# Routing weights of a mixture of experts: a selector matmul per step, or broadcast loads from device memory

### Which function is being tuned?

```python
probs = softmax(t @ gate_w.T)                    # t: [2048, 256], gate_w: [16, 256]
topv, topi = top_k(probs, 6)
topv = topv / sum(topv)
cw = zeros((T, 16)).at[arange(T)[:, None], topi].add(topv)
g = einsum('td,eid->eti', t, eg_w)
u = einsum('td,eid->eti', t, eu_w)
hh = silu(g) * u
routed = einsum('eti,edi,te->td', hh, ed_w, cw)
shared = silu(t @ sg_w.T) * (t @ su_w.T) @ sd_w.T
out = x + routed + shared
```

### Which lines change?

Shared blocks are laid first instead of last, so they are steps 0 to 2 of every group in the first body; the last body then multiplies by a weight in all its steps. The selector, its matmul and the PSUM bank go, and with them the high and low rows of `cwT`: it is now 16 rows of float32. SyncE stores each group's `cwT` to a tensor in device memory, and for each of the 88 weighted steps loads one or two expert rows of 512 weights, broadcast over partitions, in two DMAs (128 x 512 float32 together) to one of four buffers in SBUF. `hid` reads that buffer in place of the bank. The SyncE program of the five bodies is unrolled, and loads `raw_m` after the fifth step of each body, once more than before.

```diff
-WT = 2 * KD * P + D + P
-WSPLIT = WT - P
-SELP = 2 * E
+WT = 2 * KD * P + D
+RING = 4
+            weight = [sb(f"weight{r}", [P, N], at=third) for r in range(RING)]
...
-        def shared(s, last):
-            return last and s % JB >= JB - SHARED
+        FIRST = G * (JB - SHARED)
+        def shared(s, first):
+            return first and s % JB < SHARED
...
-            with sp.Fori(1, BODIES) as i:
-                sp.wait_ge(wm_ready, i * JB)
-                sp.dma_start(raw_m[:], w_moe[i]).then_inc(ld_moe, 16)
+            def load_weights(i, s):
+                g, ct = s // JB, JB * i + s % JB - SHARED
+                k = weighed(i, s, i == 0)
+                slot = k % RING
+                if k >= RING:
+                    sp.wait_ge(hid_ready, k - RING + 1)
+                else:
+                    sp.wait_ge(wo_added, 2 * G * PAIRS)
+                e = ct * P // I
+                edge = min((e + 1) * I - ct * P, P)
+                cut = edge if edge < P else P // 2
+                for lo, hi, owner in ((0, cut, e), (cut, P, e if edge == P else e + 1)):
+                    sp.dma_start(weight[slot][lo:hi, :], rows_bcast(cw_dram[owner, group_of(g)], hi - lo)).then_inc(ld_weight[slot], 16)
+
+            for i in range(BODIES):
+                for s in range(MSTEPS):
+                    if i == 0 and s % JB == 0:
+                        sp.wait_ge(cwT_ready, s // JB + 1)
+                        sp.dma_start(cw_dram[:, group_of(s // JB)], cwT[:, group_of(s // JB)]).then_inc(cw_stored, 16)
+                        sp.wait_ge(cw_stored, 16 * (s // JB + 1))
+                    if not shared(s, i == 0):
+                        load_weights(i, s)
+                    if s == JB - 1:
+                        sp.wait_ge(wm_ready, JB * (i + 1))
+                        sp.dma_start(raw_m[:], w_moe[i + 1]).then_inc(ld_moe, 16)
...
-            def weigh(i, s, first, last=False):
+            def finish(i, s, first):
                 g, j, par = s // JB, s % JB, s % 2
                 n = MSTEPS * i + s
-                if first and j == 0 and g:
-                    down(n - 1, JB - 1, 1 - par)
-                if first and j == 0:
-                    pe.wait_ge(cwT_ready, g + 1)
-                if not shared(s, last):
-                    if not first or s >= 1:
-                        pe.wait_ge(hid_ready, weighed(i, s, last))
-                    nc.tensor.matmul(CW_PS[:], wm[0][j][0:SELP, WSPLIT:WT], cwT[:, group_of(g)],
-                                     start=True, stop=True).then_inc(c_done, 1)
-                if not first or j >= 1:
+                if not first or s >= 1:
                     if j == 1 and (not first or g >= 1):
                         pe.wait_ge(acc_added, G * i + g)
                     down(n - 1, (j - 1) % JB, 1 - par)
...
-                if not shared(s, last):
+                if not shared(s, first):
                     dve.wait_ge(gated_ready, n + 1)
-                    dve.wait_ge(c_done, weighed(i, s, last) + 1)
-                    nc.vector.tensor_tensor(hid[:, par, :], CW_PS[:], gated[:, par, :], ALU.mult).then_inc(hid_ready, 1)
+                    dve.wait_ge(ld_weight[slot_of(s, first)], 32 * slot_loads(i, s, first))
+                    nc.vector.tensor_tensor(hid[:, par, :], weight[slot_of(s, first)][:], gated[:, par, :], ALU.mult).then_inc(hid_ready, 1)
...
-                link(nc.vector.tensor_tensor(cw[:, ts, :], cw[:, ts, :], per_tile(csum[:, ts]), ALU.mult))
-                link(nc.vector.tensor_copy(cw_hi[:, ts, :], cw[:, ts, :]))
-                nc.vector.tensor_copy(cw_rows[:, ts, 0:E], cw_hi[:, ts, :].bitcast(F32))
-                nc.vector.tensor_tensor(cw_rows[:, ts, E:SELP], cw[:, ts, :], cw_hi[:, ts, :].bitcast(F32),
-                                        ALU.subtract).then_inc(cw_ready, 1)
+                nc.vector.tensor_tensor(cw[:, ts, :], cw[:, ts, :], per_tile(csum[:, ts]), ALU.mult).then_inc(cw_ready, 1)
```

More of the change, by code:

```diff
@@ L35, with decoder_layer @@
 ROOT_SCALE = 2.0 ** -16
-assert NT == B and H % 2 == 0 and CT == JB * BODIES and KD == 2 and E * I % P == 0 and SHARED <= JB
+assert MSTEPS % RING == 0 and G * (JB - SHARED) % RING == 0
+assert NT == B and H % 2 == 0 and CT == JB * BODIES and KD == 2 and E * I % P == 0 and SHARED < JB
 PRODUCTS = ((0, 0), (0, 1), (1, 0))
-def decoder_layer(nc, xT, ctxT, bands, ident_in, mask_in, aw, bias, decay, columns, w_att, gateT, w_moe, out):
+def decoder_layer(nc, xT, ctxT, bands, ident_in, mask_in, aw, bias, decay, columns, w_att, gateT, w_moe, cw_dram, out):
     with ExitStack() as ctx:
@@ L110, in decoder_layer @@
             early = second.enter_context(ExitStack())
-            wm = [[sb(f"wm_{part}{j}", [P, w], F32R, early) for j in range(JB_EARLY)] for part, w in (("hi", WT), ("lo", WSPLIT))]
+            wm = [[sb(f"wm_{part}{j}", [P, w], F32R, early) for j in range(JB_EARLY)] for part, w in (("hi", WT), ("lo", WT))]
             logitT = sb("logitT", [E, N], at=early)
@@ L119, in decoder_layer @@
             cw = sb("cw", [P, NT, E], at=early)
-            cw_hi = sb("cw_hi", [P, NT, E], F32R, early)
-            cw_rows = sb("cw_rows", [P, NT, SELP], at=early)
-            cwT = sb("cwT", [SELP, NT * P], F32R, early)
+            cwT = sb("cwT", [E, NT * P], at=early)
         with ExitStack() as third:
-            for part, w in enumerate((WT, WSPLIT)):
+            for part, w in enumerate((WT, WT)):
                 wm[part] += [sb(f"wm_{('hi', 'lo')[part]}{j}", [P, w], F32R, third) for j in range(JB_EARLY, JB)]
@@ L130, in decoder_layer @@
             hh = [sb("hh_hi", [P, 2, N], F32R, third), sb("hh_lo", [P, 2, N], F32R, third)]
+            weight = [sb(f"weight{r}", [P, N], at=third) for r in range(RING)]
         Q_PS, K_PS, VO_PS, S_PS, PT_PS, O_PS = bank[0], bank[1], bank[2:4], bank[4], bank[5], bank[6]
         PREP_PS = (bank[2:4], bank[0:2], bank[4:6], bank[6:8])
-        G_PS, ACC_PS, U_PS, CW_PS, R_PS = bank[0:2], bank[2:4], bank[4:6], bank[6], bank[7]
+        G_PS, ACC_PS, U_PS, R_PS = bank[0:2], bank[2:4], bank[4:6], bank[7]
         def sems(*names):
@@ L143, in decoder_layer @@
         ld_qk = sems("ld_qk0", "ld_qk1")
+        ld_weight = sems(*(f"ld_weight{r}" for r in range(RING)))
+        cw_stored = sem("cw_stored")
         stored = sem("stored")
@@ L161, in decoder_layer @@
             "squared", "scale_ready", "logit_sbuf", "logit_T", "gate_split", "logit_done", "centred", "lexp_done", "cw_ready", "cw_T", "cwT_ready", "x_outer")
-        wm_hi_ready, wm_ready, g_done, u_done, c_done, d_done, d_half = sems(
-            "wm_hi_ready", "wm_ready", "g_done", "u_done", "c_done", "d_done", "d_half")
+        wm_hi_ready, wm_ready, g_done, u_done, d_done, d_half = sems(
+            "wm_hi_ready", "wm_ready", "g_done", "u_done", "d_done", "d_half")
         silu_ready, gated_ready, hid_ready, hh_hi, hh_lo, acc_added, final_ready, last_scaled, applied = sems(
@@ L174, in row_bcast, with rows_bcast @@
             return ap.rearrange("(o n) -> o n", o=1).to_broadcast([P, n])
+        def rows_bcast(ap, rows):
+            return ap.rearrange("(o n) -> o n", o=1).to_broadcast([rows, N])
         def qk_parts(head):
@@ L205, in decoder_layer, with weighed, slot_of, slot_loads @@
         AHEAD = G + 2
-        def shared(s, last):
-            return last and s % JB >= JB - SHARED
-        def weighed(i, s, last):
-            return MSTEPS * i + ((s // JB) * (JB - SHARED) + min(s % JB, JB - SHARED) if last else s)
+        FIRST = G * (JB - SHARED)
+        def shared(s, first):
+            return first and s % JB < SHARED
+        def weighed(i, s, first):
+            return (s // JB) * (JB - SHARED) + max(s % JB - SHARED, 0) if first else FIRST + MSTEPS * (i - 1) + s
+        def slot_of(s, first):
+            return weighed(0, s, True) % RING if first else s % RING
+        def slot_loads(i, s, first):
+            return weighed(0, s, True) // RING + 1 if first else (FIRST // RING) + (MSTEPS // RING) * (i - 1) + s // RING + 1
         @block.sync
@@ L469, in turn_weights @@
                 for b in range(TG):
-                    mm = nc.tensor.transpose(R_PS[0:SELP, cols(b)], cw_rows[:, TG * g + b, :], ident[:])
+                    mm = nc.tensor.transpose(R_PS[0:E, cols(b)], cw[:, TG * g + b, :], ident[:])
                 mm.then_inc(cw_T, 1)
@@ L555, in _ @@
                     pe.wait_ge(wo_added, 2 * G * PAIRS)
-                weigh(0, s, True)
+                finish(0, s, True)
                 if j == 3 and g + 1 < G:
@@ L562, in _ @@
                     up(i, s, False)
-                    weigh(i, s, False)
+                    finish(i, s, False)
             gate(BODIES - 1, 0, False)
@@ L569, in _ @@
                     up(BODIES - 1, s + 1, False)
-                weigh(BODIES - 1, s, False, last=True)
+                finish(BODIES - 1, s, False)
             down(MLAST - 1, JB - 1, 1, half_done=d_half)
@@ L690, in weight_rows @@
```

(25 more changed lines are left out.)

### Where does the old version spend its time?

One profiled execution on the slowest core, in us unless ns is written; L12 is line 12 of the kernel. 1 busy time (PEld: TensorE's weight loads), 2 busy tenths in 40 slices (PEclk: granted clock), 3 DMA queues, 4 the chain that ended last, 5 costly groups with the idle time before them and its releaser, 6 DMA issues.

```text
span 1071.2 us, 16905 instructions
## 1 busy us (share of the span) xinstructions
PE 1037.6 (97%) x6320; PEld 885.0 (83%) x6320; DVE 610.4 (57%) x1741; ACT 416.6 (39%) x1060; POOL 164.5 (15%) x136
## 2 busy tenths in 40 slices
PE   5979999999999999999999999999999999999996
PEld 3669999999999999999998777777777777778875
DVE  6665656556565655656567765544545454545456
ACT  2477343343534334352465554322322242233233
POOL 0002112221221222122131200200210030012000
PEclk9989999999999999999999999999999999999998
DMA  8000000000000000000000200200020001000011
GB/s 302 20 11 20 21 10 21 20 20 10 20 20 10 20 20 20 10 10 1 2 1 1 87 1 1 87 1 1 1 86 0 0 17 68 0 0 1 1 40 39
DMA packets 10681, 27.22 MB, mean 25 GB/s; under 512 B 1297, under 2 KB 3730, under 8 KB 10002
## 3 DMA queue, kind: packets, MB, share of 16 engines
q1 hardware_dynamic: 10642, 26.70, 6.8%
HBM read 24.60 MB, written 2.10 MB: 25 GB/s over the span
## 4 chain that ended last, share of the span: by engine, by line
PE 91%; DVE 5%; ACT 2%; issue 1%; DMA 0%; POOL 0%; SPq 0%; DVEq 0%; ACTq 0%
PE bank L284 72%; PE bank L352 5%; PE bank L433 5%; PE bank L515 3%; PE bank L359 3%; PE bank L297 2%; DVE hh_lo L1115 1%; PE bank L299 1%; DVE stats L873 1%; DVE xs L1093 0%; DMA w_row<-in_aw 0%; DVE hT_lo L930 0%; DVE xs L916 0%; PE bank L316 0%; ACT prob L635 0%
## 5 line engine op out<-in xcount | busy, mean ns | idle before, releaser
L635 ACT ACTIVATE prob<-prob,nbias 128x128 f32<-128x128 f32 x256 | 99.7, 391 | 190.3 <-DVE nbias L979 190.2
L284 PE MATMUL bank<-hT_hi,wm_hi 128*128 128x512 f32 x400 | 158.9, 397 | 0.4 <-ACT silu L724 0.4
L284 PE MATMUL bank<-hT_hi,wm_lo 128*128 128x512 f32 x400 | 157.8, 394 | 0.0
L284 PE MATMUL bank<-hT_lo,wm_hi 128*128 128x512 f32 x400 | 157.4, 393 | 0.0
L1101 DVE TENSOR_TENSOR gated<-bank,silu 128x512 f32<-128x512 f32 x100 | 68.9, 689 | 122.3 <-PE bank L284 113.7
L737 ACT ACTIVATE hh_hi<-hid 128x512 fp32r<-128x512 f32 x88 | 55.6, 632 | 210.8 <-DVE hid L1111 210.8
L789 POOL TENSOR_TENSOR prob<-prob,rinv 128x512 f32<-128x512 f32 x64 | 66.6, 1041 | 383.1 <-DVE rinv L991 383.1
L284 PE MATMUL bank<-wm_hi,hh_hi 128*128 128x256 f32 x400 | 121.9, 305 | 2.0 <-DVE hh_lo L1115 1.9
L284 PE MATMUL bank<-wm_lo,hh_hi 128*128 128x256 f32 x400 | 112.8, 282 | 0.0
L284 PE MATMUL bank<-wm_hi,hh_lo 128*128 128x256 f32 x400 | 112.7, 282 | 0.0
L284 PE MATMUL bank<-hT_hi,w_qk_hi 128*128 128x512 f32 x256 | 111.2, 434 | 0.0
(11 more groups left out here) (142 smaller groups left out, 2233.6 us busy)
## 6 DMA issues: line engine op xcount, KB each, us to landing
raw_m<-in_w_moe SPq DMA_DIRECT2D x5, 2240.0 KB, 8.3
raw_qk<-in_w_att SPq DMA_DIRECT2D x16, 256.0 KB, 3.0
ctx_sb<-in_ctxT SPq DMA_DIRECT2D x4, 512.0 KB, 8.4
xT_sb<-in_xT SPq DMA_DIRECT2D x4, 512.0 KB, 8.9
raw_v<-in_w_att SPq DMA_DIRECT2D x8, 256.0 KB, 3.0
raw_o<-in_w_att SPq DMA_DIRECT2D x8, 256.0 KB, 3.0
out_x<-xn SPq DMA_DIRECT2D x3, 512.0 KB, 2.9
out_x<-xn SPq DMA_DIRECT2D x2, 256.0 KB, 2.2
```

Source lines behind the costliest of these rows:

```text
L284: mm = nc.tensor.matmul(out_ap, stat(a), mov(b), start=first and n == 0, stop=last and n == total - 1, **kw)
L635: ins = nc.scalar.activation(prob[:, b, :], prob[:, b, :], ACT.Exp, bias=nbias[:, b:b + 1], scale=SCALE, accum_out=rowsum[:, b:b + 1])
```

### How fast was the old version?

| what | value |
|---|---|
| time, median of 3 | 1078.67 us (1078.39 to 1078.79) |
| profiled execution, span | 1071.2 us |
| PE busy | 1037.6 us, 97% |
| DVE busy | 610.4 us, 57% |
| ACT busy | 416.6 us, 39% |
| chain that ended last | PE 91%, DVE 5%, ACT 2% |
| PE busy from 700 to 900 us | 199.1 us |
| granted TensorE clock there | 1.00 of full speed |
| moved by DMA over the span | 27.22 MB |
| selector matmul (L515) | x88, median 492 ns, first at 579.2 us, last at 1048.5 us |

### What happened to the run time?

Change in run time: -5.1%.

The changed kernel takes 1023.24 us (1022.56 to 1023.38, four runs); the kernel before took 1078.61 us beside it. The ratio is 0.9487, with a 95% interval of 0.9457 to 0.9518: faster, by 55.4 us. The two traces differ by less: spans of 1071.2 and 1021.4 us, 49.8 us apart. In every run here with both figures the time is 1.7 to 1.9 us above its span, so the profiled execution of the kernel before took about 1073.0 us, while its timed runs beside the change took 1078.4 to 1078.8. In later runs of the same kernel 22 of 32 took 1072.7 to 1073.6 us, eight 1078.3 to 1078.9 and two 1082. So the other 5.6 us are most likely a difference between executions and no part of the change, which is read from the traces, as 49.8 us. Against 1073.0 us the change would still be faster, by 4.6%.

The account below looks back on a forecast made before the run. The prediction took TensorE to bound the expert stage: 1078.67 us less 54.6 us for 88 selector matmuls plus 0.7 us for a final `hid` gave 1024.8, taken as 1024 us, with a range of 1019 to 1031 us.

Parts of the forecast that it names:

- The main cause: Expert stage: 88 selector matmuls leave TensorE's stream, each saving 0.62 us a step, 54.6 us in all.
- What comes is off the path: Weighted steps: broadcast loads of 256 KB land in 3.0 us, issued some 17 us ahead, and `hid` keeps its slack.
- the "over 12" of the prediction: First body: three shared steps, over 12 us, cover storing a group's rows and loading them back.
- "With one exception", the hid at the end: End of the kernel: the last step becomes a weighted one, so one `hid` lies on the final chain, +0.7 us.
- The term of the selectors: All weighted steps: 88 selector matmuls at 0.62 us each, 54.6 us taken off the time.
- small waits that would go from the first body: First body: steps without the matmul also lose some small waits, so 1024.8 us was taken as 1024.
- The base of the sum: Whole kernel: the starting time of 1078.67 us, from which 54.6 us was subtracted and to which 0.7 us was added.

Follow-up runs that it names:

- the cut kernel: The changed kernel without the final layernorm of token groups 0 and 1 inside the last body; 1022.72 us as a median of four runs.

### Why was the prediction right in its range, and where its sum was wrong?

**The main cause, which the prediction had right.** The kernel is faster because 88 selector matmuls have left the stream of TensorE, which had almost no idle time (busy for 199.1 of 200 us in the middle of the expert stage), and each had cost some 0.62 us, not the 0.23 us that its 512 columns take. With one such matmul put back in each weighted step, on idle data, with nothing waited for, nothing waiting and nothing reading, the span went from 1021.4 back to 1069.4 us, 48.0 of the 49.8 us; in the undisturbed middle bodies that is 0.638 us a step.

**Why 0.62.** The prediction took the number from the distances between starts and gave no reason. It is the shape: 32 rows among matmuls of 128. The same extra matmul with 128 rows cost 0.213 us a step, and the kernel took 1039.6 us with it. By these numbers two thirds of the selector's price lay in its height. An estimate from them is that a selector padded to 128 rows would have saved some 37 us (88 x 0.425) without any load; that kernel was not run. The Trainium skill (TensorEngine Tiling (Array Packing), Key Properties) says that changing the tiling mode, and not just the tile, drains TensorE; the 0.4 us that the 32-row form costs beyond the other agree with that, and the traces show the added distance on both sides of it (0.32 us to its own start and 0.43 to the next, where the other form has 0.23 and 0.23), but not what happens in it.

**What comes is off the path.** Right for the loads, and only because of the order: a broadcast of 128 KB landed in 3.0 us, `hid` never waited for one, and three shared steps covered the store (1.6 us) and the load back. They take 10.3 to 12.2 us from `gated` to `gated`, a little less than the "over 12" of the prediction. With the shared blocks last again the same loads held up the first body by 24.0 us, 18.4 of them as four waits of `hid` for its DMA.

**"With one exception", the hid at the end: the step that failed.** The prediction took TensorE as the bound in every step and charged one `hid`, 0.7 us. By its terms the last body with the end should have gained 8 x 0.62 - 0.7 = 4.3 us. It gained 0.6. Twelve multiplies `hid` had moved into it, VectorE was busy 54.1 us where it had been 46.9, and its steps were asked for sooner, so in the last two of its four groups of tokens a chain over VectorE and ScalarE was the bound. That stretch also holds the layernorms of two finished groups and, in its last steps, 2.8 us of `gated`, `hid` and `hh_hi` a step. Two runs show the cause. With the shared blocks last again, and so the 12 `hid` elsewhere, the gain there rose from 0.6 to 3.9 us. With the two layernorms left out of both kernels it rose to 3.1 us. The final `hid` itself, the one term that the prediction charged, cost 0.1 us and not 0.7: from the last `gated` to the end it is 13.65 us against 13.53, because the `hh_hi` of the shared block in that place had waited for TensorE just as long. The slack had been read from steps in the middle bodies and was carried to the last body, which has other work.

**The term of the selectors elsewhere.** In the first body 20 of them gave 10.5 us and not 12.4; TensorE idled there 0.8 us where it had idled 0.2, and the other 1.3 us stay unexplained. The prediction rounded its sum down for small waits that would go from the first body; it went the other way. The middle bodies gave 38.7 us and not 37.2; 0.54 us a body of it is the first step, which took 5.39 us before and now takes 4.24, where its neighbours went from 4.85 to 4.24. With the 32-row matmul put back it takes 5.3 us again in two of these bodies, so it belongs to the price of that form.

**The base of the sum.** The prediction subtracted distances read in a trace of 1071.2 us from timed runs of 1078.67 us, which lie 7.5 us above that span, where in every run with both figures the two are 1.8 us apart. The in-trace gain was 49.8 us and not the 53.9 of the sum. The measured 1023.2 us came within 1.6 us of it because the timed runs of the kernel before carried 5.7 us more than its trace (1073.0 us with the 1.8 added), which the runs of the changed kernel happened not to carry. Taken from 1073.0 us, the same sum would have given 1019 us. So the closeness was luck, two errors of 4.1 and 5.7 us that nearly cancel, while the main mechanism was right.

### What carries over to other kernels?

Read the price of a small matmul in a saturated stream from the distances between its neighbours' starts, and suspect its shape: one of 32 rows between full ones cost three times a full one, so one padded to full height is worth a trial before it is replaced. When work leaves the bounding engine, look for the stretch in which another engine is next, and in which the change adds work to that engine; the gain ends there. Before subtracting terms of a trace from a measured time, check that the trace's span and the time belong together.

### What did the runs show of the hardware?

Executions of one kernel fell on levels some 5 to 6 us apart: with the 32-row matmul put back 1070.7 to 1071.2 or 1076.0 to 1076.7 us, the changed kernel without the layernorm in its last body 1019.7 to 1019.9 or 1025.6 to 1026.1. The kernel before had a third at 1082 us, twice in 32 runs, which stays unexplained. The trace of the cut kernel is one of the upper level, and some 5.6 of its 6.1 us have come by 60 us. The timeline of PE in the changed kernel (four matmuls of 256 columns to a row):

```profile
31.77 2.08 PE L333 MATMUL bank<-wsum,xT_sb 128*128 128x256 f32 x4
...
38.71 1.13 PE L333 MATMUL bank<-wsum,xT_sb 128*128 128x256 f32 x4
```

And in the changed kernel without the layernorm in its last body, whose work is the same up to there:

```profile
39.12 2.08 PE L333 MATMUL bank<-wsum,xT_sb 128*128 128x256 f32 x4
...
51.20 1.13 PE L333 MATMUL bank<-wsum,xT_sb 128*128 128x256 f32 x4
```

TensorE had been busy without a break since 14 us in both. Four matmuls of this form fall from 2.08 to 1.13 us after 38 us in one and after 50 us in the other. The ratio is 1.84, near the factor of two between the levels of the clock, 1.2 and 2.4 GHz. DMA is not the cause: its share is 0.00 from 30 to 38 us, and they still take 2.08. But the column of the granted clock shows 1.00 from 30 to 50 us in both traces, so that it is the clock is likely and not shown. The Trainium skill (TensorE: Matmul & The Clock Gate, What's actually happening) says that the number of matmuls that run at the low clock varies from run to run of the same kernel; the same page (Seeing it yourself) warns that clock events in traces have been seen to be unreliable. The shift from 38 to 50 us agrees with the first, and the 1.00 beside matmuls of 2.08 us would fit the second. That the 1078.6 us of the kernel before have this origin is likely by their size, but no trace of such an execution exists: the trace of the kernel before has its change of rate at 38.6 us.
